# Self-attention scores in row tiles of 32, with operands split per group and the maximum as the bias of the exponential

**Profiler page.** One profiled execution on the slowest core, in us unless ns is written; L12 is line 12 of the kernel. 1 busy time (PEld: TensorE's weight loads), 2 busy tenths in 40 slices (PEclk: granted clock), 3 DMA queues, 4 the chain that ended last, 5 costly groups with the idle time before them and its releaser, 6 DMA issues. The chain is left out here.

```text
span 1803.4 us, 25504 instructions
## 1 busy us (share of the span) xinstructions
PE 1547.5 (86%) x7180; PEld 1243.6 (69%) x7180; DVE 1184.1 (66%) x1843; ACT 890.0 (49%) x1334; POOL 522.3 (29%) x470
## 2 busy tenths in 40 slices
PE   3899989999999994888997997998859999999765
PEld 2677777777777773676775776777648887787544
DVE  6888888878888872573274465546337777777654
ACT  5666665666666651451252243234116666666543
POOL 0111211111111112110430241051225666766333
PEclk9899999999999997877987996997879999999887
DMA  7766666666666653201001001000067999999776
GB/s 235 255 220 212 220 198 218 221 228 223 221 218 214 215 166 127 76 13 35 24 6 41 23 6 41 15 10 18 7 250 217 272 255 271 254 265 267 244 225 199
DMA packets 83325, 289.71 MB, mean 161 GB/s; under 512 B 14833, under 2 KB 15858, under 8 KB 76114
## 3 DMA queue, kind: packets, MB, share of 16 engines
q1 hardware_dynamic: 63282, 246.67, 40.1%
q0 software_dynamic: 20000, 42.55, 11.0%
HBM read 254.77 MB, written 34.41 MB: 160 GB/s over the span
## 5 line engine op out<-in xcount | busy, mean ns | idle before, releaser
L490 DVE TENSOR_TENSOR xa_ctx_lo<-xa_raw,xa_ctx_hi 128x1024 fp32r<-128x1024 f32 x256 | 320.7, 1279 | 52.9 <-ACT xa_ctx_hi L359 50.3
L359 ACT ACTIVATE xa_ctx_hi<-xa_raw 128x1024 fp32r<-128x1024 f32 x256 | 264.7, 1056 | 115.1 <-PE xa_summed L84 58.3
L1908 DVE TENSOR_TENSOR ex_w_lo<-ex_w_raw,ex_w_hi 128x1024 fp32r<-128x1024 f32 (+1 forms) x96 | 169.8, 1771 | 84.8 <-ACT ex_w_hi L1779 83.1
L82 PE MATMUL ex_up<-ex_w_hi,ex_xT_hi 128*128 128x512 f32 x320 | 139.9, 437 | 37.1 <-DVE ex_w_lo L1908 34.6
L1779 ACT ACTIVATE ex_w_hi<-ex_w_raw 128x1024 fp32r<-128x1024 f32 (+1 forms) x96 | 143.3, 1496 | 44.9 <-DMA ex_w_raw<-W_expert 44.9
L1728 POOL DMA_INDIRECT out<-ex_y,ex_near_pair x64 | 130.2, 2035 | 111.8 <-ACT ex_y L1813 56.9
L82 PE MATMUL xa_summed<-xa_ctx_hi,xa_probsT_hi 128*128 128x512 f32 x256 | 106.0, 414 | 47.1 <-DVE xa_probsT_lo L490 47.1
L83 PE MATMUL ex_up<-ex_w_lo,ex_xT_hi 128*128 128x512 f32 x320 | 131.9, 412 | 0.0
L84 PE MATMUL ex_up<-ex_w_hi,ex_xT_lo 128*128 128x512 f32 x320 | 131.9, 412 | 0.0
L312 POOL PARTITION_ALL_REDUCE xa_all_max<-xa_tok_max x16 | 18.5, 1159 | 361.6 <-DVE xa_tok_max L539 361.6
L82 PE MATMUL xa_scores<-xa_ctx_hi,xa_cw_hi 128*128 128x512 f32 x256 | 102.7, 401 | 7.6 <-DVE xa_cw_lo L490 7.6
(11 more groups left out here) (264 smaller groups left out, 4031.2 us busy)
## 6 DMA issues: line engine op xcount, KB each, us to landing
ex_w_raw<-W_expert SPq DMA_DIRECT2D x50, 1536.0 KB, 8.9
xa_raw<-ctx_cols SPq DMA_DIRECT2D x128, 512.0 KB, 4.7
xa_raw<-ctx_rows SPq DMA_DIRECT2D x128, 512.0 KB, 4.5
out<-sa_acc SPq DMA_DIRECT2D x18, 256.0 KB, 2.0
xa_x_in<-x SPq DMA_DIRECT2D x16, 256.0 KB, 5.0
xa_raw<-W_lT SPq DMA_DIRECT2D x8, 512.0 KB, 4.7
x_rows<-xa_x SPq DMA_DIRECT2D x16, 256.0 KB, 3.8
normed_rows<-sa_xn SPq DMA_DIRECT2D x16, 256.0 KB, 2.0
```

What stands on the lines that cost most here:

```text
L82: nc.tensor.matmul(out, sh, mh, start=first, stop=False)
L359: return nc.scalar.activation(out, src, ACT.Copy)
L490: return V.tensor_tensor(out, raw, hi.bitcast(F32), ALU.subtract)
L1908: return V.tensor_tensor(out, raw, hi.bitcast(F32), ALU.subtract)
```

**Old kernel.**

| what | value |
|---|---|
| median of 3 runs | 1801.34 us (1795.25 to 1806.26) |
| profiled execution: its own time, its span | 1805.52 us, 1803.4 us |
| TensorE matmul busy | 1547.5 us (86%) |
| VectorE busy | 1184.1 us (66%) |
| ScalarE busy | 890.0 us (49%) |
| GpSimd busy | 522.3 us (29%) |

**Reference program.**

```python
x = x + xattn(layernorm(x), ctx_1024, ...)          # cross-attention, 16 batches of 128 tokens, context of 2048
# self-attention, 16 heads of 32
q, k, v = (proj(W) for W in (Wq, Wk, Wv))           # of layernorm(x)
scores = jnp.einsum('bhqd,bhkd->bhqk', q, k) / jnp.sqrt(jnp.float32(512))
attn = jax.nn.softmax(scores, axis=-1)
x = x + jnp.einsum('bhqk,bhkd->bhqd', attn, v)
x = x + ffn(layernorm(x), ...)                      # top 4 of 32 experts, and a shared expert
```

**Modification.** q and k are taken straight out of PSUM into high and low parts, once for a group and for all four j: ScalarE writes the high part (for q with the scale of the softmax multiplied in), VectorE the low part. The copy `qkT`, the block diagonal, its zeroing and GpSimd's share of the low parts are gone. A score product now has the 32 rows of one head as contraction and 128 keys as columns, so that a bank of scores of four heads takes 4 x 3 matmuls of 32x128 by 32x128 in place of 3 of 128x128 by 128x512. The order of the heads within the probabilities changes, which `place_of` undoes. VectorE takes the negated maximum, and ScalarE reads the scores from PSUM with that as the bias of the exponential, one instruction for each head in place of one for four. TensorE issues the scores of j+1 in quarters between the quarters of the transpositions of j.

```diff
-            def attend(g, j):
-                for c in range(4):
-                    act.wait_ge(shift_done.sem, shift_done.value(g, 4 * j + c + 1))
-                    four = probs[:, 4 * c:4 * c + 4, :]
-                    nc.scalar.activation(four, four, ACT.Exp, scale=float(D) ** -0.5).then_inc(exp_done.sem, 1)
+            def projected_high(g, c):
+                act.wait_ge(qk_done.sem, qk_done.value(g, c + 1))
...
+                if c < CQ // 2:
+                    nc.scalar.activation(q_hi[:, c, :], S[:, c, :], ACT.Copy, scale=SCALE).then_inc(qk_hi_done.sem, 1)
+                else:
...
+                    copy(k_hi[:, c - CQ // 2, :], S[:, c - CQ // 2, :]).then_inc(qk_hi_done.sem, 1)
+
+            def attend(g, j):
                 if j == 0:
-                    act.wait_ge(k_zeroed.sem, k_zeroed.value(g, 2))
...
+                    act.wait_ge(x_moved.sem, x_moved.value(g, 0))
+                for c in range(4):
+                    act.wait_ge(max_done.sem, max_done.value(g, 4 * j + c + 1))
+                    act.wait_ge(probs_turned.sem, probs_turned.value(g, 4 * (j - 1) + c + 1))
+                    for r in range(4):
+                        h = 4 * c + r
+                        last = nc.scalar.activation(probs[:, h, :], S[:, c, r * P:(r + 1) * P], ACT.Exp, bias=neg_max[:, h:h + 1])
+                    last.then_inc(exp_done.sem, 1)
...
-                    V.tensor_tensor(probs[:, heads, :], S[:, c, :].rearrange("p (r n) -> p r n", n=P),
-                                    head_max[:, heads].unsqueeze(2).to_broadcast([P, 4, P]), ALU.subtract).then_inc(shift_done.sem, 1)
...
+                    V.tensor_reduce(neg_max[:, 4 * c:4 * c + 4], S[:, c, :].rearrange("p (r n) -> p r n", n=P), AX.X, ALU.max,
+                                    negate=True).then_inc(max_done.sem, 1)
+
+            def projected_low(g, c):
+                dve.wait_ge(qk_hi_done.sem, qk_hi_done.value(g, c + 1))
+                if c < CQ // 2:
+                    V.scalar_tensor_tensor(q_lo[:, c, :], S[:, c, :], SCALE, q_hi[:, c, :].bitcast(F32), ALU.mult, ALU.subtract)\
+                        .then_inc(qk_lo_done.sem, 1)
+                else:
+                    low(k_lo[:, c - CQ // 2, :], S[:, c - CQ // 2, :], k_hi[:, c - CQ // 2, :]).then_inc(qk_lo_done.sem, 1)
...
-            def score(g, j):
-                pe.wait_ge(k_lo_done.sem, k_lo_done.value(g, 2 * j + 2))
-                pe.wait_ge(qk_lo_done.sem, qk_lo_done.value(g, 3 * j + 3))
-                pe.wait_ge(qk_read.sem, qk_read.value(g, CQ))
-                for c in range(CQ // 2):
-                    if j:
-                        pe.wait_ge(shift_done.sem, shift_done.value(g, 4 * (j - 1) + c + 1))
-                    product(nc, S[:, c, :], (q_hi[:, c, :], q_lo[:, c, :]), (k_hi[:, c, :], k_lo[:, c, :]), True, True)\
-                        .then_inc(scored.sem, 1)
...
+            def score(g, j, c):
+                if j == 0:
+                    pe.wait_ge(qk_lo_done.sem, qk_lo_done.value(g, CQ))
+                else:
+                    pe.wait_ge(exp_done.sem, exp_done.value(g, 4 * (j - 1) + c + 1))
+
+                rows = slice(c * HD, (c + 1) * HD)
+                for n in range(4):
+                    last = product(nc, S[:, c, n * P:(n + 1) * P], (q_hi[rows, n, tokens_of(j)], q_lo[rows, n, tokens_of(j)]),
+                                   (k_hi[rows, n, tokens_of(j)], k_lo[rows, n, tokens_of(j)]), True, True)
+                last.then_inc(scored.sem, 1)
...
-                for j in range(1, G):
-                    if j + 1 < G:
-                        score(g, j + 1)
-                    turn_probs(g, j)
+                for j in range(G):
+                    for q in range(4):
+                        if j + 1 < G:
+                            score(g, j + 1, q)
+                        turn_probs(g, j, q)
                     mix(g, j)
-                    turn_normed(g, G + j - 1)
+                    if j:
+                        turn_normed(g, G + j - 1)
```

More of the change, by code:

```diff
@@ L795, in self_attention_and_routing @@
     CF = 512 // P
-    V_ORDER = [(n + G - 1) % G for n in range(G)]
     VW = HD + 1
@@ L817, in self_attention_and_routing @@
         rstd = m.sb("rstd", [P, 1])
-        qkT = m.sb("qkT", [P, CQ, G * P])
+        q_hi = m.sb("q_hi", [P, CQ // 2, G * P], F32R)
+        q_lo = m.sb("q_lo", [P, CQ // 2, G * P], F32R)
         v = m.sb("v", [P, G, H, VW])
@@ L821, in self_attention_and_routing @@
         probsT = m.sb("probsT", [P, H, P])
-        head_max = m.sb("head_max", [P, H])
+        neg_max = m.sb("neg_max", [P, H])
         head_inv = m.sb("head_inv", [P, H])
@@ L857, in self_attention_and_routing @@
         empty_near = m.sb("empty_near", [P, STATIC, 2], I32)
-        q_hi, q_lo = xnT_hi[:, :, (G - 1) * P:G * P], xnT_lo[:, :, (G - 1) * P:G * P]
         k_hi, k_lo = hT_hi, hT_lo
+        SCALE = float(D) ** -0.5
         S = m.ps("scores", [P, 4, BANK])
@@ L883, in self_attention_and_routing @@
         qk_done = m.tally("qk_done", CQ)
-        qk_read = m.tally("qk_read", CQ)
         v_done = m.tally("v_done", G)
@@ L888, in self_attention_and_routing @@
         scored = m.tally("scored", 4 * G, 1)
[L889 to L892, removed]
+        qk_hi_done = m.tally("qk_hi_done", CQ)
+        qk_lo_done = m.tally("qk_lo_done", CQ)
         max_done = m.tally("max_done", 4 * G)
-        shift_done = m.tally("shift_done", 4 * G)
         exp_done = m.tally("exp_done", 4 * G)
@@ L925, in self_attention_and_routing @@
         x_next = stage[0].rearrange("p (j d) -> p j d", j=G)
[L927 to L932, removed]
         def flat(ap):
@@ L1008, in inverse_spread @@
                 nc.gpsimd.tensor_tensor(rstd[:], var_eps[:], eps_pow[:, 1:2], ALU.pow).then_inc(rstd_steps.sem, 1)
[L1010 to L1025, removed]
             for n in range(G):
@@ L1029, in step @@
             def step(g, more):
-                k_low(g, 0)
-                k_low(g, 1)
                 for j in range(G):
-                    if j + 2 < G:
-                        k_low(g, j + 2)
                     inverse_spread(g, G + j)
@@ L1038, in step @@
                         inverse_spread(g + 1, n)
-                    zero_k(g + 1)
                 pool.wait_ge(zeroed, 16 * 7)
@@ L1072, in normed_high @@
                 copy(xnT_hi[:, :, j * P:(j + 1) * P], turn[n % 2][:].rearrange("p (k t) -> p k t", k=KD)).then_inc(xnT_hi_done.sem, 1)
-            def project_out(g, c):
+            def projected_high(g, c):
                 act.wait_ge(qk_done.sem, qk_done.value(g, c + 1))
@@ L1077, in project_out @@
                     act.wait_ge(scored.sem, scored.value(g, 0))
[L1078 to L1082, removed]
-                if j == 0:
-                    act.wait_ge(k_zeroed.sem, k_zeroed.value(g, 2))
[L1085 to L1089, removed]
-            def attend(g, j):
-                for c in range(4):
-                    act.wait_ge(shift_done.sem, shift_done.value(g, 4 * j + c + 1))
-                    four = probs[:, 4 * c:4 * c + 4, :]
-                    nc.scalar.activation(four, four, ACT.Exp, scale=float(D) ** -0.5).then_inc(exp_done.sem, 1)
+                if c < CQ // 2:
+                    nc.scalar.activation(q_hi[:, c, :], S[:, c, :], ACT.Copy, scale=SCALE).then_inc(qk_hi_done.sem, 1)
+                else:
+                    if c == CQ // 2:
+                        act.wait_ge(down_done.sem, down_done.value(g, 0))
+                    copy(k_hi[:, c - CQ // 2, :], S[:, c - CQ // 2, :]).then_inc(qk_hi_done.sem, 1)
+            def attend(g, j):
+                if j == 0:
+                    act.wait_ge(x_moved.sem, x_moved.value(g, 0))
+                for c in range(4):
+                    act.wait_ge(max_done.sem, max_done.value(g, 4 * j + c + 1))
[4 more added lines that the diff above has]
+                    last.then_inc(exp_done.sem, 1)
             def probsT_out(g, j):
@@ L1139, in step @@
                 for c in range(CQ):
-                    project_out(g, c)
-                score_operands_high(g, 0)
-                score_operands_high(g, 1)
+                    projected_high(g, c)
+                act.wait_ge(w_lo, NW + 1)
                 attend(g, 0)
-                act.wait_ge(w_lo, NW + 1)
                 for j in range(G):
                     probsT_out(g, j)
-                    if j + 2 < G:
-                        score_operands_high(g, j + 2)
                     if j + 1 < G:
@@ L1203, in normed_low, with maximum @@
                     xnT_hi[:, :, j * P:(j + 1) * P]).then_inc(xnT_lo_done.sem, 1)
-            def maximum_and_shift(g, j):
-                def maximum(c):
+            def maximum(g, j):
+                for c in range(4):
                     dve.wait_ge(scored.sem, scored.value(g, 4 * j + c + 1))
[L1209 to L1216, removed]
-                    V.tensor_tensor(probs[:, heads, :], S[:, c, :].rearrange("p (r n) -> p r n", n=P),
```

(63 more changed lines are left out.)

**Effect.** Change in run time: +7.6%.

The changed kernel takes 1939.96 us (median of 4 runs, 1936.54 to 1946.21) against 1803.8 us before (median of 4 runs, the three of the table before and one more). The ratio is 1.0756, with a 95% interval of 1.0719 to 1.0794: 7.6% slower.

The account below looks back on a forecast made before the run. TensorE was taken to set the pace: 9 us more a group for scores, less 2 us of waits, made 7 us a group and 28 us in four groups. Expected was 1830 us, between 1785 and 1885 us.

Parts of the forecast that it names:

- The price of a score matmul: Attention scores on TensorE: 48 matmuls at 0.13 us, 6.2 us a batch, 25 us a group, 9 us more than before.
- The clock: TensorE in the attention: shorter matmuls with semaphores between them could keep the clock low, adding up to as much again.
- likeliest case: Whole program: 1830 us expected, with 28 us more over four attention groups; slower by over 1% had chance 0.60.
- The freed engines: Work taken from VectorE and GpSimd in the attention: ends only short waits on TensorE's path, about 2 us a group.

**Why the prediction was wrong.**

The direction was right, and so was the place: TensorE paces the attention, and 134 of the 136 us lie between the first score of a group (four of the 16 batches) and the routing behind its attention: 398.0 us in four groups, 263.8 us before. The size was wrong: 28 us more were forecast, in a range of 1785 to 1885 us, and 136 us came.

**The main cause.** The 16 head scores of a batch became 48 matmuls of 32 rows and 128 columns, issued 12 at a time on the same quarter of the rows of TensorE, so that they ran one after another; and the clock granted to TensorE fell to 0.50 in the group's first score series and, in the second group, was 0.50 from 958.2 to 1040 us, through the later batches. In one batch the two together took scores and transpositions from 7.55 to 15.24 us and the mix (the product with v, which the change leaves alone) from 3.91 to 6.84 us: 10.6 us. Two runs show that the shape and its issue are the cause. With only the shape put back (128 rows, 512 columns) the kernel took 1806.06 us, as the kernel before did on the same chip (1806.41 us). With the shape of the change kept, but the scores ahead of the transpositions and the four row groups (of 32 rows each) in turn from one matmul to the next, it took 1799.34 us; with the order alone put back it took 1897.67 us, so the turns gave another 98 us. Each of these three is one run, and the differences are far larger than the spread of the kernel before (1802.66 to 1816.16 us in 13 runs).

**The price of a score matmul: mis-sized.** The prediction took 0.13 us for a score matmul from the transpositions, which had run at the full clock, so 6.2 us a batch and 25 us a group. At the full clock that was near: 12 took 1.48 us (954.66 to 956.14 us), so 5.9 us a batch. But most of the matmuls ran at half the clock with 0.21 us a step, 12 of them 2.75 us with the start (959.47 to 962.22 us), so 11.0 us a batch. The four series of the second group took 36.3 us, where 25 us were forecast and 16 us were measured before. The step that failed is that a price read at one level of the clock was used for all four series; the old series had been priced at both levels, 2.8 and 5.0 us.

**The clock: named, and left out of the sum.** The prediction said that short matmuls could keep the clock low and add as much again, and left that out of its likeliest case. It was the largest term, and what it did to the transpositions and the mix, whose work the change leaves as it was, stood in the sum at nothing: of the 37.1 us that the second group's stretch grew (65.40 to 102.51 us), the scores are 20.3 us and everything else 16.8 us. A quarter of a batch (12 score matmuls and 4 transpositions) took 2.07 us at the full clock and 3.79 us at the lower one. At 2.07 us a batch would take 4 x 2.07 + 0.76 + 3.91 + 1.03 (its quarters, a wait, the mix and one more set of transpositions), about 14.0 us, an estimate from rows of the two traces, against 23.87 us measured and 13.24 us before. The kernel before also fell to half the clock after its mix (0.53 in the score series at 929 us), but came back to 1.00 for the transpositions at 934 us. With the quarters in the order of the change, scores of 32 rows and 512 columns left the clock at 0.50 over a batch (1860.41 us in all), and so did scores of 128 rows and 128 columns (1896.66 us); with 128 rows and 512 columns it came back to 1.00. Why the chip withholds the full clock from such work was not shown.

**The clock alone is not the cause either.** With the row groups in turn the score series ran at 0.52 and the batch at 0.64, lower than the 0.76 before, and yet the batch took 12.48 us. The low clock doubles what TensorE does one at a time; 48 matmuls in a row are what there was to double.

**Row groups side by side: missed.** The prediction priced 48 matmuls as a row of single ones in any order. With the row groups in turn, four start in one step of 0.11 us, where one starts in the changed kernel. The Trainium skill, TensorE: Matmul & The Clock Gate, section "Why this matters for your kernels", says this of small contractions: "K=32 single mm = same time as K=128; gain is tile concurrency". By that sentence the change as it is issued has no gain to expect from 32 rows. The trace agrees on both halves: 0.21 us a step with 32 rows and with 128 at the lower clock, and four at once when the row groups differ.

**Going between 32 and 128 rows: missed.** The transpositions use 128 rows, so every quarter goes there and back. At the lower clock a quarter took 3.79 us, and 3.33 us with 128 rows in the scores: 0.46 us for a pair of switches, four pairs a batch. The Trainium skill, TensorEngine Tiling (Array Packing), section "Key Properties", says that a change of the tiling mode, not merely of the tile, drains TensorE. Those 0.46 us are in line with it; that a drain is what takes them, the runs do not show.

**The freed engines: right, for the total.** The prediction gave only short waits, about 2 us a group or 8 us in all, for all the work taken from VectorE and GpSimd. With scores of the old shape and order, and the rest of the change kept, the ratio to the kernel before was 1.0 (0.9972 to 1.0028), so even those 8 us do not show in the total. The wait of 1.64 us ahead of a group's first score is gone in that kernel's trace, but its four mixes in the second group took 22.07 us in place of 17.42 us, which is more than such waits are worth.

**What to carry to other kernels.**

Before a large matmul is cut into many small ones on part of the rows, look at how they are issued: 48 score matmuls at the same low clock took about 11 us as four runs of 12 on one row group each with transpositions between them, 8.06 us with the four runs side by side, and 2.72 us with the groups in turn. Price a TensorE stage at both levels of the clock, the work that the change leaves alone included, and look where the clock had come back before; here that was in the score series of 128 rows and 512 columns, which the change took away. Work taken from engines that do not set the pace is worth the waits that it ends, and no more.

**What the runs showed of the hardware that was not expected.**

TensorE can be busy without a gap and still be granted half the clock. In the changed kernel it was busy for 15.05 of 15.05 us at 0.50 (length of the stretch, then the busy time of TensorE and of the other engines, then the clock):

```profile
974.95:990.00 15.05, 15.05 (x65) 13.37 (x64) 6.12 (x13) 1.79 (x3) 0.76 (x2) 0.50 0.04 17
```

A step from one matmul of 128 columns to the next doubles with it, from 0.11 to 0.21 us, whether they use 32 rows or 128. Which mixture of work the chip grants the full clock was not settled: with the scores cut into quarters between the transpositions, the clock was 0.50 over a batch with either dimension at its small size, and came back to 1.00 with both at their old size; with both small, in the old order, it came back in part (0.59 over a batch).
